# The first layer's attention done by row block instead of by head, its tables loaded block by block, its copies on ScalarE

## The edit

The tables are loaded one block at a time, each pair after the pair before has landed, and six 512 KB weight transfers of the first expert are moved ahead of them. The maximum of the twins is written head-major into a separate buffer (`joined`), reading with a stride of eight elements, and one reduction replaces the halving tree. The attention then runs in 24 units (block, head) of 128 x 384: exponential, three turned pieces, a copy by ScalarE (VectorE did it before), three products. The tail runs block by block: blocks 0 and 1 are finished before `attended(2)` is called; their ELU exponentials stand after the 18th and the 21st exponential in ScalarE's order. TensorE starts with 42 filler matmuls of 128 x 384 before the first unit, the 28 behind the attention are gone, and ten stand before the last block's turn of `xn`.

```diff
--- before.py
+++ after.py
@@ -244,7 +244,9 @@
         cpl = holdf[:, 2816:2816 + 2 * NODES].rearrange("p (t n) -> p t n", t=NT)
         known = node_rows1[:, 0, :, :].rearrange("p t n -> p (t n)").rearrange("p (m n) -> p m n", m=KT)
         qsum = sb("qsum", [P, 2, 12])
-        rowmax = holdf[:, 0:NODES * HEADS // 2]
+        joined = [work[:, :, :, :].rearrange("p a b n -> p (a b n)")[:, NODES * HEADS:2 * NODES * HEADS], big[:, 0, :], big[:, 1, :]]
+        eT0 = edge_rows[:, :, :, :].rearrange("p r w n -> p (r w n)")[:, NT * NODES * HEADS:(NT + 1) * NODES * HEADS].rearrange("p (u n) -> p u n", u=HEADS)
+        elux = joined[0][:, 0:NT * DIM].rearrange("p (t n) -> p t n", t=NT)
 
         qT = hold[:, :, :].rearrange("p a b -> p (a b)")[:, 0:3072].rearrange("p (a c n) -> p a c n", a=2, c=3)
 
@@ -415,6 +417,16 @@
         def z_and_m_tiles(i):
             return [tile for s in range(SUB) for tile in z_tiles(2)(i)[s:s + 1] + m_tiles(i)[s:s + 1]]
 
+        UNITS0 = NT * HEADS
+
+        weights0 = []
+        for u in range(UNITS0):
+            weights0.append(("weight", u))
+            if u >= 2:
+                weights0.append(("copy", u - 2))
+        weights0 += [("copy", UNITS0 - 2), ("copy", UNITS0 - 1)]
+        act0 = {what: n + 1 for n, what in enumerate(weights0)}
+
         tanh_at = block_tiles(z_and_m_tiles)
         sine_at = block_tiles(m_tiles, z_tiles(2))
         mish_at = block_tiles(z_tiles(1), m_tiles)
@@ -460,12 +472,6 @@
                         sp.wait_ge(tab_sum, 2 * (w * NT + t) + 2)
                         sp.dma_start(rows0[w][t * P:(t + 1) * P, :], node_rows0[:, 1 - w, t, :]).then_inc(rows0_written[w], 16)
 
-                for side in written:
-                    sp.wait_ge(side, 16 * ET // 2)
-                sp.wait_ge(count_g, ET)
-                for t in range(NT):
-                    for table, dst in zip(pair_tables, (big, odd)):
-                        sp.dma_start(dst[:, t, :], table.rearrange("(t p n) h -> t p (n h)", t=NT, p=P)[t]).then_inc(big_loaded[t], 16)
                 for wait in f0_before:
                     sp.wait_ge(*wait)
 
@@ -477,9 +483,18 @@
                     slot, loaded, _ = slots0[3 * j + 2]
                     sp.dma_start(slot.rearrange("p (k n) -> p k n", k=2), a["L0_ffn_W2"][e, 2 * j * P:(2 * j + 2) * P, :].rearrange("(k p) n -> p k n", p=P)).then_inc(loaded, 16)
 
-                for j in range(JT0 // 2):
-                    if j == 2:
-                        sp.wait_ge(routed0.sem["gather_product"], KT * routed0.groups)
+                for j in range(2):
+                    load(0, j)
+                for side in written:
+                    sp.wait_ge(side, 16 * ET // 2)
+                sp.wait_ge(count_g, ET)
+                for t in range(NT):
+                    if t:
+                        sp.wait_ge(big_loaded[t - 1], 32)
+                    for table, dst in zip(pair_tables, (big, odd)):
+                        sp.dma_start(dst[:, t, :], table.rearrange("(t p n) h -> t p (n h)", t=NT, p=P)[t]).then_inc(big_loaded[t], 16)
+                sp.wait_ge(routed0.sem["gather_product"], KT * routed0.groups)
+                for j in range(2, JT0 // 2):
                     load(0, j)
                 with sp.Fori(1, EXPERTS) as e:
                     for j in range(JT0 // 2):
...
@@ -627,7 +646,9 @@
                 while placed <= e - max(LATE0, min(2 * RING0, 3 * RING0 - e // 4)):
                     place_logits(placed)
                     placed += 1
-            deviations(3)
+            for n in range(2 * NT):
+                deviation(n // 2)
+            deviations(1)
 
             def gather_sources(n):
 
@@ -750,21 +771,26 @@
                     source_onehot(e + 1)
                 leaky_out(e)
 
-            for h in range(HEADS):
-                if h >= 2:
-                    act.wait_ge(e_turned, NT * (h - 1))
-                for t in range(NT):
+            def elu(t):
+
+                act.wait_ge(elu_in, t + 1)
+                step(act.activation(elux[:, t, :], elux[:, t, :], ACT.Exp), elu_ex)
+
+            for kind, u in weights0:
+                t, h = divmod(u, HEADS)
+                if kind == "weight":
                     if h == 0:
                         act.wait_ge(max_r, t + 1)
-                    step(act.activation(eh[:, h % 2, t, :], big[:, t, :].rearrange("p (n h) -> p h n", h=HEADS)[:, h, :],
+                    step(act.activation(odd[:, t, h * NODES:(h + 1) * NODES], joined[t][:, h * NODES:(h + 1) * NODES],
                                         ACT.Exp, bias=mneg[:, t, h:h + 1], accum_out=den[:, t, h:h + 1]), e_ready)
-
-            def elu(first):
-                for t in range(NT):
-                    act.wait_ge(elu_in, first + t + 1)
-                    step(act.activation(vn[:, t, :], vn[:, t, :], ACT.Exp), elu_ex)
-
-            elu(0)
+                else:
+                    act.wait_ge(e_turned, u + 1)
+                    step(act.activation(eT0[:, u % HEADS, :], bank[u % 4][:, 0:NODES], ACT.Copy), e_ready)
+                if (kind, u) == ("weight", 2 * HEADS + 1):
+                    elu(0)
+                if (kind, u) == ("weight", 2 * HEADS + 4):
+                    elu(1)
+            elu(2)
             load_rows(1, 1)
 
             turn(xT)
@@ -1117,36 +1143,12 @@
             for t in range(NT):
                 step(dve.tensor_copy(count[:, t, :], bank[5 + t][:, 0:NODES]))
 
-            for t in range(NT):
-                dve.wait_ge(big_loaded[t], 32)
-                step(dve.tensor_tensor(big[:, t, :], big[:, t, :], odd[:, t, :], ALU.max))
-                width = NODES * HEADS // 2
-                step(dve.tensor_tensor(rowmax[:, 0:width], big[:, t, 0:width], big[:, t, width:2 * width], ALU.max))
-                while width > 3 * HEADS:
-                    width //= 2
-                    step(dve.tensor_tensor(rowmax[:, 0:width], rowmax[:, 0:width], rowmax[:, width:2 * width], ALU.max))
-                step(dve.tensor_reduce(mneg[:, t, :], rowmax[:, 0:width].rearrange("p (n h) -> p h n", h=HEADS), AX.X, ALU.max))
-                step(dve.tensor_scalar(mneg[:, t, :], mneg[:, t, :], -1e30, -1.0, ALU.max, ALU.mult), max_r)
-
-            def turned_weights(h):
-
-                for d in range(NT):
-                    dve.wait_ge(e_turned, turned_heads[0] * NT + d + 1)
-                    step(dve.tensor_copy(eT[:, h % 2, d, :], bank[d][:, 0:NODES]), eT_ready)
-                turned_heads[0] += 1
-
-            turned_heads = [0]
-            for h in range(HEADS):
-                turned_weights(h)
-            step(dve.tensor_scalar(den[:, :, :], den[:, :, :], 1e-30, None, ALU.max))
-            step(dve.reciprocal(den[:, :, :], den[:, :, :]))
             def shifted(dst, layer, shift):
 
                 for t in range(NT):
                     step(dve.tensor_tensor(dst[:, t, :], dst[:, t, :], row(layer, shift), ALU.add))
 
             shifted(x, 0, "L0_gnn_beta")
-            dve.wait_ge(y_g, HEADS)
 
             def per_head(ap, t):
                 return ap[:, t, :].unsqueeze(2).to_broadcast([P, HEADS, HD])
@@ -1154,14 +1156,58 @@
             def heads(ap):
                 return ap.rearrange("p (h d) -> p h d", h=HEADS)
 
+            def join(t):
+
+                dve.wait_ge(big_loaded[t], 32)
+                by_head = joined[t].rearrange("p (h n) -> p h n", h=HEADS)
+                one, other = (table[:, t, :].rearrange("p (n h) -> p h n", h=HEADS) for table in (big, odd))
+                step(dve.tensor_tensor(by_head, one, other, ALU.max))
+                step(dve.tensor_reduce(mneg[:, t, :], by_head, AX.X, ALU.max))
+                step(dve.tensor_scalar(mneg[:, t, :], mneg[:, t, :], -1e30, -1.0, ALU.max, ALU.mult), max_r)
+
+            def attended(t):
+
+                dve.wait_ge(y_g, t + 1 if t < 2 else HEADS)
+                step(dve.tensor_scalar(den[:, t, :], den[:, t, :], 1e-30, None, ALU.max))
+                step(dve.reciprocal(den[:, t, :], den[:, t, :]))
+                step(dve.tensor_tensor(heads(y[:, t, :]), heads(bank[5 + t][:, :]), per_head(den, t), ALU.mult))
+                step(dve.tensor_scalar(elux[:, t, :], y[:, t, :], 0.0, None, ALU.min), elu_in)
+
+            def activated(t):
+
+                dve.wait_ge(elu_ex, t + 1)
+                step(dve.scalar_tensor_tensor(y[:, t, :], y[:, t, :], 0.0, elux[:, t, :], ALU.max, ALU.add))
+                step(dve.scalar_tensor_tensor(y[:, t, :], y[:, t, :], -1.0, xn[:, t, :], ALU.add, ALU.add))
+                moments(y, t)
+                step(dve.scalar_tensor_tensor(y[:, t, :], y[:, t, :], mv[:, t, 0:1], row(0, "L0_gnn_gamma"), ALU.subtract, ALU.mult))
+
+            def added_to_x(t):
+
+                dve.wait_ge(rstd_ready, NT * norms[0] + 2 * t + 1)
+                step(dve.scalar_tensor_tensor(x[:, t, :], y[:, t, :], rstd[:, t:t + 1], x[:, t, :], ALU.mult, ALU.add))
+                moments(x, t)
+
```

(110 more changed lines are left out.)

## The program it belongs to

```python
logit[n, m, h]          # one per edge and head, -inf where there is no edge
top  = max(logit, over m)                      # by node n and head h
e    = exp(logit - top);  den = sum(e, over m)
y    = elu((e / den) @ v[:, head h]) + xn      # 384 x 512
x    = x + layernorm(y) * gamma + beta
xn   = layernorm(x)                            # then router, top 2 of 8 experts, expert FFN
```

## Baseline

| what | value |
|---|---|
| time, median of three (lowest to highest) | 1748.99 us (1744.02 to 1749.3) |
| the profiled execution | 1748.29 us, span 1746.6 us |
| busy over the span | PE 86%, VectorE 49%, ScalarE 33%, GpSimd 25% |
| chain that ended last, by engine | PE 62%, DVE 17%, issue 9%, DMA 5%, ACT 4% |
| the stretch 270 to 375 us: first table transfer issued | 279.83 us |
| first exponential | 298.81 us |
| first turned piece on TensorE | 320.02 us |
| granted TensorE clock, 280 to 320 / 340 to 370 us | 0.50 / 1.00 |

### One profiled run, no edit

One profiled execution on the slowest core, in us unless ns is written; L12 is line 12 of the kernel. 1 busy time (PEld: TensorE's weight loads), 2 busy tenths in 40 slices (PEclk: granted clock), 3 DMA queues, 4 the chain that ended last, 5 costly groups with the idle time before them and its releaser, 6 DMA issues.

```text
span 1746.6 us, 18435 instructions
## 1 busy us (share of the span) xinstructions
PE 1499.2 (86%) x6007; PEld 917.9 (53%) x6008; DVE 858.3 (49%) x1813; ACT 580.3 (33%) x1236; POOL 435.4 (25%) x354
## 2 busy tenths in 40 slices
PE   6999772788899998869999988689776999998999
PEld 3455441756676675435555554355345644874444
DVE  2477665563122113256777644775677123661442
ACT  1155441511111111266777742443171201421000
POOL 1478771010000000552554100233000002840100
PEclk9999996678999999989999999799886999998999
DMA  9887676102767433762555101223001345530122
GB/s 329 318 272 233 211 240 253 59 30 86 235 217 255 143 111 115 184 135 60 103 109 114 31 1 61 73 72 108 0 5 33 121 168 192 157 85 24 49 72 91
DMA packets 117802, 225.06 MB, mean 129 GB/s; under 512 B 13392, under 2 KB 56016, under 8 KB 116960
## 3 DMA queue, kind: packets, MB, share of 16 engines
q1 hardware_dynamic: 78192, 117.03, 19.8%
q0 software_dynamic: 29952, 88.30, 18.5%
q10 hardware_dynamic: 9584, 18.79, 3.1%
HBM read 205.79 MB, written 18.28 MB: 128 GB/s over the span
## 4 chain that ended last, share of the span: by engine, by line
PE 62%; DVE 17%; issue 9%; DMA 5%; ACT 4%; POOL 3%; SPq 0%; DVEq 0%; POOLq 0%; ACTq 0%
PE bank L1743 21%; PE bank L1995 8%; PE bank L2293 5%; PE bank L2249 4%; PE bank L2008 4%; PE bank L1901 3%; PE bank L1795 2%; PE bank L2029 2%; DMA edge_rows<-edge_destination_rows,dstc 1%; DVE work L1387 1%; DVE stats L1029 1%; DVE edge_rows L1083 1%; DVE edge_rows L1081 1%; PE bank L1892 1%; PE bank L1843 1%
## 5 line engine op out<-in xcount | busy, mean ns | idle before, releaser
L600 POOL TENSOR_TENSOR rstd<-varp,half 128x1 f32<-128x1 f32 x36 | 29.0, 805 | 816.6 <-DVE varp L1031 816.6
L1743 PE MATMUL bank<-wring,hold 128*128 128x512 f32 x384 | 175.3, 604 | 14.7 <-DVE hold L1357 14.7
L1743 PE MATMUL bank<-wring,xT 128*128 128x512 f32 x288 | 129.6, 609 | 7.1 <-DMA wring<-in_L_gnn_Ww 3.7
L1743 PEld LDWEIGHTS bank<-wring,hold 128*128 128x128 f32 x384 | 72.9, 193 | 96.8 <-issue 74.9
L1302 DVE SCALAR_TENSOR_TENSOR big<-bank,b1e,big 128x128 f32<-128x128 f32 (+1 forms) x64 | 24.5, 383 | 155.1 <-ACT big L791 155.1
L742 ACT ACTIVATE leak<-bank 128x512 f32<-128x512 f32 x96 | 52.1, 595 | 136.3 <-PE bank L1892 136.3
L1743 PEld LDWEIGHTS bank<-wring,xT 128*128 128x128 f32 x288 | 55.9, 195 | 77.6 <-issue 73.6
L1901 PE MATMUL bank<-leak,wsel 128*8 128x256 f32 x384 | 88.8, 385 | 0.4 <-DVE logit L1099 0.4
L2293 PE MATMUL bank<-wring,xT 128*128 128x512 f32 x192 | 87.5, 602 | 0.0
L644 POOL DMA_INDIRECT ring<-message_destination_rows,dstc x48 | 82.0, 1708 | 16.2 <-issue 14.3
L637 POOL DMA_INDIRECT ring<-message_source_rows,srcc x48 | 51.8, 1079 | 123.0 <-PE bank L2068 94.3
(11 more groups left out here) (336 smaller groups left out, 3242.1 us busy)
## 6 DMA issues: line engine op xcount, KB each, us to landing
wring<-in_L_ffn_W SPq DMA_DIRECT2D x64, 512.0 KB, 4.7
more<-in_L_ffn_W SPq DMA_DIRECT2D x48, 512.0 KB, 5.6
wring<-in_L_ffn_experts SPq DMA_DIRECT2D x16, 512.0 KB, 4.4
wring<-in_L_gnn_W SPq DMA_DIRECT2D x12, 512.0 KB, 4.8
pair_logits<-leak ACTq DMA_DIRECT2D x3, 1536.0 KB, 12.0
pair_logits_odd<-leak ACTq DMA_DIRECT2D x3, 1536.0 KB, 14.3
big<-pair_logits SPq DMA_DIRECT2D x3, 1536.0 KB, 13.4
edge_rows<-pair_logits_odd SPq DMA_DIRECT2D x3, 1536.0 KB, 16.6
```

What stands on the lines that cost most here:

```text
L1743: last = pe.matmul(out, lhs(k), rhs(k), start=(k == 0), stop=(k == n - 1))
```

## On the chip

Change in run time: -0.7%.

The kernel now takes 1733.85 us, median of nine runs (1726.41 to 1739.27), beside 1746.12 us for nine runs of the kernel before (1741.19 to 1749.3). The ratio is 0.993, interval 0.9911 to 0.9949: 12.3 us faster, where 21 were forecast. The traced execution is the fastest of its nine, 1726.41 us with a span of 1724.5 us, so the two traces lie 22 us apart, more than the medians do.

What follows compares the result with a forecast made beforehand. A serial chain of waits, 91 us from table issue to the last turn of xn, was to shrink by 18 to 21 us; with half of the router's 2 to 6 us added, 1728 us was expected, range 1717 to 1740.

Steps and rivals of the forecast that it cites:

- the one term priced at "a microsecond or two": Edge stage: the six weight transfers moved ahead of the tables may slow it by a microsecond or two.
- Joins: VectorE before the attention: 3.4 us maximum plus 3.3 us reduction per block; block 0 ready at 296.5 us, block 2 at 315.5.
- 42 fillers: TensorE before the first unit: 0.65 us each, from near 276 us to about 303.5, where unit 0 starts.
- A unit: Attention on ScalarE: 0.5 us exponential, 0.2 sum and 0.49 copy, 1.2 us in all; TensorE needs about 1.0 at full clock.
- The attention: The 24 units by block and head: first ELU at unit 17, near 324.5 us, and the end near 334 us.
- The tail: VectorE after the attention: blocks 0 and 1 need 7.6 us each, to 340 us, block 2 about 10; last xn at 350 to 353.
- The router's stretch: Behind the attention, at clock 0.50 before: a clock still full there gives 2 to 6 us more, half of it counted.
- The expert stage: Behind the attention and router: TensorE bounds it, so nothing there should take the gain back.

## Looking back

### Why the prediction held for the attention, and what it left out

**The direction and the range held; the gain was mis-sized.** 1728 us was forecast, 21 us under the 1749 of the three runs then known. Measured were 1733.85 beside 1746.12, a gain of 12.3 us. The main cause of the gain is the new order by row block, which lets the attention and the serial tail of one block run while the next is loaded and worked on: from the first table issue to the last turn of `xn` the kernel went from 91.4 to 70.7 us (71.2 in a second trace), where 18 to 21 us less were forecast.

**What takes 7 to 8 us of it away is the one term priced at "a microsecond or two": the weight transfers moved ahead of the tables.** With these six transfers put back behind the tables and nothing else changed, the kernel took 1726.78 us, 20.7 under the kernel before on that chip and 7.1 under the changed kernel; the changed kernel without the waits between its table loads, run beside it on the same chip, took 1733.81, and the two sets of runs don't overlap. The failed step is their price. They run beside the edge stage's gathers, and a gather's median landing between 75 and 150 us went from 5.3 us before to 8.6. The edge stage took 225.9 us in the mean of five traces with the weights ahead (222.5 to 227.9) and 221.1 in three without (219.5 to 222.2): 4.8 us. Single traces scatter by several us (the first with the weights ahead had 222.5), so the price rests on the time of the whole kernel, and the stage only says where most of it falls. The other 2 us of the 7 aren't placed, as the part that no kernel here touches scatters from 1345.6 to 1352.9 us. The Trainium skill (DMA: Bandwidth & Descriptors, section "Issuing engines are not separate DMA queues") states that transfers run on the same 16 engines and interleave whichever engine issued them. The traces agree, with a gather at 8.6 us beside the weights and 5.5 without. The rows that should have warned were in the profile before. Its columns are us, busy time of TensorE, its weight loads, VectorE, ScalarE and GpSimd, then the clock, the DMA share and GB/s:

```profile
50.00:100.00 50.00, 44.68 (x177) 22.74 (x176) 27.58 (x35) 14.77 (x28) 27.14 (x26) 0.97 0.85 318
100.00:150.00 50.00, 45.22 (x269) 25.59 (x268) 39.89 (x54) 27.79 (x53) 39.95 (x34) 1.00 0.75 241
```

The DMA engines were 85% busy from 50 to 100 us and 75% from 100 to 150, and GpSimd, which issues the gathers, 40 of 50 us.

**Joins.** The forecast took 3.4 us for the maximum, as before, and 3.3 for the reduction. The reduction took 3.35, but the maximum 5.8, since it now reads both tables with a stride of eight elements: a join is 9.4 us instead of the 6.7 forecast (8.3 in the kernel before, with its tree of maxima). Block 2 was ready 40.9 us after the first table issue, where 35 were forecast. This cost almost nothing: ScalarE waited 0.4 us for block 2's join, as the fillers and the 16 units of blocks 0 and 1 had kept it busy until then. With the waits between the loads taken out, block 2's join began 2.5 us sooner after the issue and the stretch changed by 0.3 us.

**Fillers, units and tail.** 42 fillers were to take 27.5 us and took 27.4, and held TensorE 3.7 us past block 0's first exponential. A unit was to take 1.2 us at full clock. It took 1.26 in blocks 0 and 1, but 1.81 in block 2, where the clock fell to 0.50: the forecast of a full clock through the attention missed there. The attention was to end 54 us after the first table issue and ended about 59 us after it. With the waits between the table loads taken out the clock stayed full and it ended after 54. The same 18 last products of the attention, in the changed kernel and then without those waits:

```profile
337.68 3.94 PE L1993 MATMUL bank<-hold,edge_rows 128*128 128x64 f32 x18
339.53 2.22 PE L1991 MATMUL bank<-hold,edge_rows 128*128 128x64 f32 x18
```

This cost nothing either, since VectorE was at block 1's tail until 343.7 us, 2 us past the attention's end; with the full clock the stretch took 70.4 us. The tail from block 1's products to the last `xn` was to take about 25 us and took 25.0 (328.3 to 353.2). So the path that sets the stretch, fillers, 16 units and VectorE's tail, came out as summed, while the two larger misses, the joins and block 2's clock, fell beside it. By the forecast's own times block 2 was ready 7 us before its first unit and the attention ended 6 us before VectorE came to block 2's tail; the misses used up all of the first margin and all but 2 us of the second. That the stretch still matched is in part luck, as somewhat larger misses would have shown.

**How the 20 us divide.** With the tail of all blocks held until the attention was done the stretch took 80.9 us and the kernel 1745.36, no faster than before: half of the gain is blocks 0 and 1 finished under block 2's work. Without the 42 fillers the stretch took 76.7 us and the kernel 1739.4, so the clock that they bring is worth 5.5 to 6 us in the new order, net of the 2.3 us by which they hold back the first unit. In the old order with 67 fillers the stretch took 87.9 and the kernel 1745.45, so the clock alone would have given 3.6 us there, with ScalarE's strided exponentials (996 ns each) as the limit. The clock's return is not the cause of the gain, but part of it. If the parts add up, some 5 us are left for the attention's earlier start and its exponentials without the stride (615 ns instead of 1002); no run separates these two.

**The router's stretch** was to give 2 to 6 us from a full clock, half of it counted. It gave 1.4 to 1.9 us (27.0 to 25.6 and less): the ten fillers brought the clock to 1.00 before the last turn, and it was at 0.50 again from 360 to 380 us. TensorE waits on VectorE in that stretch (it was busy 3.13 us of the five from 365 us).

**The expert stage** takes nothing back, as forecast: from TensorE's first gather product on, the six traces with the new attention average 1349.5 us and the two with the old one 1349.2.

**Open.** All six kernels with the new attention issue their first gather at 59.5 to 60.6 us, and the two with the old one at 57.6 and 59.3. TensorE waits longer there for the first weights (3.7 and 4.7 us in the two old ones, 5.0 to 6.7 in the six new), in code that the change doesn't touch. No run isolates this, and it is at most 3 us.

### What to carry to other kernels

When a stage waits for data in blocks, order the work behind it by block and let one block's serial tail run under the next block's work: that was half of the gain here, and holding it back alone lost all that the time showed. A transfer moved to a "free" earlier moment may find the DMA engines busy there, as it did here at a price of 7 us: read the DMA share and the landing times of that stage, not of the one that it is taken from. And before a stride is moved from one engine to another, price it on both.

### What the runs showed of the hardware that was not expected

- A stride of eight float32 elements costs VectorE as well as ScalarE. The maximum of two 128 x 3072 tables took 3358 ns contiguous and 5814 ns with both inputs strided; ScalarE's exponential of 128 x 384 took 1002 ns strided and 615 ns contiguous. The Trainium skill (SBUF — State Buffer, section "Door 1: The DMA port swizzle", the note on lines of 16 bytes) says that an access which crosses to a new line pays a penalty, so that float32 strides freely only up to four elements. The two pairs of rows agree with a penalty at eight; no run here tries four.
- The clock didn't return on TensorE's attention work alone. Without the fillers it stayed at 0.50 from before the first unit at 307 us to 350 us, with TensorE shown busy for the whole of every stretch from 310 us on. In the kernel before the same kinds of instruction, turned pieces and 64-column products, started at 317 us at 0.50 and were at 1.00 by 335 us. What makes the difference is not shown.
- In the changed kernel the clock fell to 0.71 and 0.50 between 325 and 335 us, where the two ELU exponentials stand between ScalarE's units and TensorE was busy only 4.4 us of the first five. With those two moved behind the attention it stayed at 1.00 to 340 us, as the line below shows. But it also stayed at 1.00 to 345 us with the two where they are and only the waits between the table loads taken out, so that ScalarE never waited for block 2's join. So the two exponentials alone don't bring the clock down; that they and the wait for the join together do, fits the traces but is not shown. The stretch with the two moved:

```profile
330.00:340.00 10.00, 9.91 (x71) 8.21 (x71) 0.00 (x0) 9.46 (x25) 0.00 (x0) 1.00 0.00 0
```
